# Graph-attention kernel on one core: where the lower tiles of two symmetric matrices are transposed

## The chip, the cores and the metric

One core of a Trainium2 chip runs the whole kernel. The metric is the device time of one execution in microseconds, median of several. Engines are named as the profile does: PE (TensorE), PEld (its weight loads), DVE (VectorE), ACT (ScalarE), POOL (GpSimd), SP (SyncE, which here only issues DMAs).

## The reference

For each of 8 batches x is [1024, 512] float32; adj is [1024, 1024], zeros and ones, one for all batches.

```
h = relu(layernorm(x))
z_l, z_g, v = h W_lang^T, h W_grav^T, h W_V^T
A_l = relu(cosine of rows of z_l) * (1 - I)
A_g = exp(-d2(rows of z_g) / (2 sigma^2)) * (1 - I)
K   = w * rowstochastic(A_l * adj) + (1 - w) * rowstochastic(A_g * adj)
out = x + (K v) W_O^T
```

A_l and A_g are symmetric; adj is not. So only tiles on and above the diagonal of A have to be computed, but each row of K needs the tiles below too.

## The kernel before, in words

T = 8 tiles of 128 rows. Matmuls run in float16 with every operand split in a high and a low half, three passes (PASSES) each. W_V and W_O are multiplied beforehand. m is L (language) or G (gravity).

One batch on PE goes through three stretches, in an order written out by hand (`order(last)`): the diagonal tiles ("diag"), the products v (8), the row vectors ("row"); then the 20 "off" pieces, the upper tiles of A row by row, up to four tiles (512 columns) in one piece; then nine steps s = 0 to 8, in which the z products of the next batch (16 pieces, two in each of steps 0 to 6, then one and one) alternate with `aggregate(s - 1)`, the product K v of one row of K. The last batch has no z and another order; its line numbers are the same ones.

The upper tiles lie in `tri` (float32, 36 tiles for L and 36 for G). DVE's `finish` (L839) writes them from the product banks, ACT's `exp_row` (L653) takes the exponential of each row of G. The tiles below the diagonal of row i are the tiles (j, i), j < i, transposed: PE's `raws(m, i)` transposes them with float32 identity matmuls (L920) into three product banks `raw_bank`, and DVE's `mask` multiplies them by the adjacency from there (L777), then the tiles on and above the diagonal from `tri` (L782), with the row sums as accumulators. Four small instructions (L788 to L791) make the row's scales `wr`; ACT scales the L part (`scale_language`, L644), DVE adds the G part (`combine`, L796). Then K's row is split in float16 high (`high_row`, ACT L640) and low (`low_row`, DVE L801), and SP sends both through a DMA transpose into `KT` (L413), which `aggregate` (L1077) reads. DVE adds x to the product (L906) and SP stores it (L367).

Rows 0 and 1 of K are made during the off pieces (`MASK_AT`, `SCALE_AT`, `COMBINE_AT`, `SPLIT0_AT`), row s + 2 in step s. There are three `mask_l` buffers, two `mask_g`, three `KT`, two rows of adjacency `adjm` (loaded by SP once `wr` of the row two before is there, L391; POOL then clears the diagonal, `clear_diagonal`, L500), and one product bank for `aggregate` in all batches but the last. `z` pieces go round four banks, each freed by DVE's low half (L676); ACT makes the high half (L525). POOL also does the layernorm's scalars of the next batch (L474 to L481).

Of the kernel before, what the change touches and what calls it, by code (L numbers as in the profile page):

```python
# [30 lines left out]
I32 = mybir.dt.int32  # L31
ALU = mybir.AluOpType
# [3 lines left out]
P = 128  # L36
# [12 lines left out]
def gnn_kernel(nc, x, adj, w_lang, w_grav, w_v, w_o, gate_logit, log_sigma, out):  # L49
# [6 lines left out]
    ROW_AT = [sum(T - r for r in range(i)) for i in range(T + 1)]  # L56
# [71 lines left out]
    MASK_AT = {5: (0, L), 7: (0, G), 9: (1, L), 11: (1, G)}  # L128
    SCALE_AT = {8: 0, 12: 1}
# [10 lines left out]
    with ExitStack() as ctx:  # L140
# [9 lines left out]
        colT_bank = kv_bank  # L150

# [9 lines left out]
        tri = sb("tri", [P, 2, ROW_AT[T] * P])  # L161
# [77 lines left out]
        corner_done, exp_ready = sem("corner_done"), sem("exp_ready")  # L239
        raw_full, raw_masked = sem("raw_full"), sem("raw_masked")  # L240
# [19 lines left out]
        def adj_turn(b, i):  # L260

            return (b * T + i) % AB, (b * T + i) // AB + 1

# [49 lines left out]
        def product_bank(i, last):  # L313

            return raw_bank[2] if last and i % 2 == 1 else kv_bank

        def tri_at(m, i, j, n):

            at = (ROW_AT[i] + j - i) * P
            return tri[:, m, at:at + n * P]  # L320
# [29 lines left out]
        def _(sp):  # L350
# [47 lines left out]
            def batch(b, last):  # L398
# [50 lines left out]
        def _(pool):  # L449
# [72 lines left out]
        def _(act):  # L522
# [55 lines left out]
            def batch(b, last):  # L578
# [10 lines left out]
                for kind, k in order(last)[DG:]:  # L589
# [19 lines left out]
                    if kind == "off" and ends_row(k):  # L609
                        exp_row(b, off_pieces[k][1])  # L610
                    if kind == "off" and k in SCALE_AT:
# [6 lines left out]
                for s in range(T + 1):  # L618

                    if s < T and not last:  # L620
                        if s > 0:
                            high_row(b, last, s)
# [3 lines left out]
                    for k in z_behind(s):  # L626
                        if not last:
                            high("z", b + 1, k, where["z", k][0])
                    if s + ahead < T:
                        scale_language(b, s + ahead)  # L630

            def high_row(b, last, i):
# [7 lines left out]
                nc.scalar.activation(kn_of[i % 2][:, HI, :], masked(L, i), ACT.Copy).then_inc(k_hi, 1)  # L640

# [20 lines left out]
        def _(dve):  # L662
# [100 lines left out]
            def mask(b, i, m, last):  # L763
# [8 lines left out]
                scalar, op = ((0.0, ALU.max), (1.0, ALU.min))[m]  # L772
                for piece, (pm, pi, j, n) in enumerate(raw_pieces):
                    if (pm, pi) == (m, i):

                        dve.wait_ge(raw_full, nth(RAW, b, piece))
# [26 lines left out]
            def batch(b, last):  # L803
# [114 lines left out]
        def _(pe):  # L918
# [82 lines left out]
            def batch(b, last_batch):  # L1001
# [7 lines left out]
                def raws(m, i):  # L1009

                    for piece, (pm, pi, j, n) in enumerate(raw_pieces):
                        if (pm, pi) == (m, i):
                            raw, before = raw_at(piece, last_batch)
                            if before is not None:
                                pe.wait_ge(raw_masked, nth(RAW, b, before))
# [9 lines left out]
                for kind, k in order(last_batch):  # L1025
# [25 lines left out]
                    if kind == "off":  # L1051
                        m, i, j, n = off_pieces[k]
                        gram(m, i, j, n, bank_[:, 0:n * P]).then_inc(full["off"], 1)
                        if k == RAW1_AT:
# [11 lines left out]
                def aggregate(i):  # L1066

                    turns = 2 if last_batch else 1
# [14 lines left out]
                for s in range(T + 1):  # L1083
# [3 lines left out]
                    if s < T:  # L1087
                        z_next(2 * s)
                        if s + ahead < T:
# [3 lines left out]
                    if s + ahead < T:  # L1093
# [30 lines left out]
```

## Time and profile before

| | |
|---|---|
| runs | 1313.92 us median of 3 (1311.89 to 1313.98) |
| profiled execution | 1311.93 us, span 1310.2 us |
| busy, share of the span | PE 98%, PEld 54%, DVE 61%, ACT 33%, POOL 12% |
| DMA, share of 16 engines | 41.6% (the one queue of SP) |
| chain that ended last | PE 85%, DVE 6%, ACT 3%, POOL 2%, DMA 1% |

The span is what the profiler saw of the execution; the time is that plus 1.7 us around it. A busy PE in this profile is one whose matmuls follow each other without a gap; starts of successive groups in the timeline tell what a group costs.

### The profile page before, as it was taken

Reading aid. Unit: us, or ns where it says so; the run is one execution under the profiler, and the core shown is the slowest. Engines: PE = TensorE matmul, PEld = TensorE weight load, DVE = VectorE, ACT = ScalarE, POOL = GpSimd, SP = SyncE. Lnnn points to the kernel's source line nnn. Section 1 sums busy time; section 2 is a strip of 40 time slices with the busy share of each in tenths; the row PEclk is TensorE's granted clock in tenths of the full one; section 3 lists DMA queues with packets and bytes.
Section 4 is the critical chain, followed back from the end, with each engine's and each line's share of the span. In section 5 each row is a group of like instructions: output and inputs, shape, how many; then the busy total and the mean of one; then the engine's idle time right before and its main releaser. Section 6 shows DMA issues by size and latency. Waiting matters only on the chain.

```text
span 1310.2 us, 20390 instructions
## 1 busy us (share of the span) xinstructions
PE 1290.2 (98%) x7995; PEld 709.1 (54%) x7995; DVE 802.4 (61%) x2134; ACT 431.5 (33%) x703; POOL 160.6 (12%) x409
## 2 busy tenths in 40 slices
PE   7999999999999999999999999999999999999998
PEld 4465554655546555555556465564554655546554
DVE  5456774467735676366862677536775367743685
ACT  4334331343214332152331533215332253322231
POOL 4112010210002101030000300112010120100000
PEclk9999999999999999999999999999999999999999
DMA  6015265334644345442554415534264243651147
GB/s 241 1 34 110 67 155 127 90 81 94 154 106 114 65 109 133 113 113 49 136 136 115 97 49 135 139 97 97 57 158 124 82 99 79 145 129 33 49 105 185
DMA packets 233599, 137.65 MB, mean 105 GB/s; under 512 B 198688, under 2 KB 198688, under 8 KB 233504
## 3 DMA queue, kind: packets, MB, share of 16 engines
q1 hardware_dynamic: 233504, 136.36, 41.6%
q8 instruction: 63, 1.03, 0.3%
q14 instruction: 32, 0.26, 0.1%
HBM read 71.30 MB, written 16.78 MB: 67 GB/s over the span
## 4 chain that ended last, share of the span: by engine, by line
PE 85%; DVE 6%; ACT 3%; POOL 2%; issue 2%; DMA 1%; POOLq 0%; SPq 0%; DVEq 0%
PE bank L933 57%; PE bank L1077 23%; PE bank L920 4%; DVE v L676 1%; ACT KT L530 1%; DVE stats L690 1%; POOL ln L476 1%; PE bank L979 1%; DVE kn L682 1%; ACT v L525 1%; DVE mask_g L811 1%; POOL ln L479 0%; ACT tri L585 0%; DMA tri<-in_L_gnn_W_O_dram 0%; POOL ln L478 0%
## 5 line engine op out<-in xcount | busy, mean ns | idle before, releaser
L933 PE MATMUL bank<-zT 128*128 128x128 f16 (+3 forms) x3456 | 381.2, 272 | 0.0
L933 PE MATMUL bank<-hT,W 128*128 128x512 f16 x1536 | 349.1, 379 | 0.0
L933 PEld LDWEIGHTS bank<-zT 128*128 128x128 f16 x3456 | 258.5, 98 | 119.9
L1077 PE MATMUL bank<-v,KT 128*128 128x512 f16 x1152 | 256.1, 379 | 0.0
L933 PEld LDWEIGHTS bank<-hT,W 128*128 128x128 f16 x1536 | 150.0, 98 | 168.5 <-issue 0.6
L1077 PEld LDWEIGHTS bank<-v,KT 128*128 128x128 f16 x1152 | 112.7, 98 | 128.9 <-issue 0.2
L933 PE MATMUL bank<-W,hT 128*128 128x512 f16 x768 | 170.4, 379 | 3.8 <-ACT rows L604 3.8
L525 ACT ACTIVATE zT<-bank 128x512 f16<-128x512 f32 x128 | 75.2, 593 | 293.3 <-PE bank L933 293.3
L676 DVE TENSOR_TENSOR zT<-bank,zT 128x512 f16<-128x512 f32 x128 | 88.2, 689 | 123.3 <-ACT zT L525 123.2
L839 DVE SCALAR_TENSOR_TENSOR tri<-bank,col,rows 128x512 f32<-128x512 f32 (+3 forms) x160 | 93.6, 589 | 78.2 <-PE bank L933 77.0
L500 POOL TENSOR_SCALAR_AFFINE_SELECT adjm<-adjm 128x128 f32<-128x128 f32 x64 | 49.8, 779 | 721.7 <-DMA adjm<-in_adj_dram 721.7
L644 ACT ACTIVATE mask_l<-mask_l,wr 128x1024 f32<-128x1024 f32 x64 | 73.5, 1148 | 169.3 <-DVE wr L791 169.3
L933 PEld LDWEIGHTS bank<-W,hT 128*128 128x128 f16 x768 | 73.5, 98 | 88.7 <-ACT rows L604 5.0
L796 DVE SCALAR_TENSOR_TENSOR mask_l<-mask_g,wr,mask_l 128x1024 f32<-128x1024 f32 x64 | 82.2, 1284 | 52.1 <-ACT mask_l L644 51.4
L653 ACT ACTIVATE tri<-tri,beta 128x1024 f32<-128x1024 f32 (+3 forms) x64 | 49.6, 775 | 189.3 <-DVE tri L839 189.2
L906 DVE SCALAR_TENSOR_TENSOR xr<-bank,vun,xr 128x512 f32<-128x512 f32 x64 | 47.9, 748 | 92.9 <-PE bank L1077 85.2
L1077 PE MATMUL bank<-v,rows 128*128 128x512 f16 x384 | 85.5, 379 | 1.1 <-DVE xr L906 1.1
L920 PE MATMUL bank<-ident,tri 128*128 128x128 f32 x496 | 72.9, 277 | 8.5 <-DMA tri<-in_L_gnn_W_O_dram 6.4
L920 PEld LDWEIGHTS bank<-ident,tri 128*128 128x128 f32 x496 | 61.8, 143 | 28.4 <-issue 6.7
L676 DVE TENSOR_TENSOR v<-bank,v 128x512 f16<-128x512 f32 x64 | 44.1, 690 | 49.0 <-ACT v L525 48.8
L530 ACT ACTIVATE KT<-KT,ln 128x512 f32<-128x512 f32 x56 | 45.5, 812 | 52.1 <-POOL ln L481 51.5
L1077 PEld LDWEIGHTS bank<-v,rows 128*128 128x128 f16 x384 | 37.5, 98 | 44.9 <-DVE xr L906 1.6
(102 smaller groups left out, 916.2 us busy)
## 6 DMA issues: line engine op xcount, KB each, us to landing
adjm<-in_adj_dram SPq DMA_DIRECT2D x64, 512.0 KB, 3.2
xr<-in_x_dram SPq DMA_DIRECT2D x64, 256.0 KB, 2.9
out_dram<-xr SPq DMA_DIRECT2D x64, 256.0 KB, 2.3
KT<-in_x_dram SPq DMA_DIRECT2D x56, 256.0 KB, 3.2
v<-in_x_dram SPq DMA_DIRECT2D x4, 512.0 KB, 12.0
tri<-in_L_gnn_W_O_dram SPq DMA_DIRECT2D x1, 1024.0 KB, 5.5
tri<-in_L_gnn_W_V_dram SPq DMA_DIRECT2D x1, 1024.0 KB, 8.2
tri<-in_L_gnn_W_lang_dram SPq DMA_DIRECT2D x1, 1024.0 KB, 11.2
```

Of the source, the lines that this page charges most:

```text
L500: nc.gpsimd.affine_select(out=d, in_=d, compare_op=ALU.not_equal, fill=0.0, base=0, pattern=[[-1, P]], channel_multiplier=1).then_inc(adj_ ...
L525: nc.scalar.activation(split_target(kind, k, HI), split_source(kind, where), ACT.Copy).then_inc(hi_ready[kind], 1)
L530: nc.scalar.activation(t, t, ACT.Relu, bias=ln[:, i, 3:4], scale=ln[:, i, 1:2]).then_inc(h_ready, 1)
L644: nc.scalar.activation(masked(L, i), masked(L, i), ACT.Copy, scale=wr[:, i % 2, L:L + 1]).then_inc(lscaled, 1)
L653: nc.scalar.activation(t, t, ACT.Exp, scale=beta[:, 0:1]).then_inc(exp_ready, 1)
L676: nc.vector.tensor_tensor(split_target(kind, k, LO), split_source(kind, where), split_target(kind, k, HI), ALU.subtract).then_inc(lo_ready ...
L796: nc.vector.scalar_tensor_tensor(masked(L, i), masked(G, i), wr[:, i % 2, G:G + 1], masked(L, i), ALU.mult, ALU.add).then_inc(k_ready, 1)
L839: return nc.vector.scalar_tensor_tensor(tri_at(m, i, j, n), src, col[:, m, i:i + 1], rows[:, m, j * P:(j + n) * P], op, op)
L906: nc.vector.scalar_tensor_tensor(xr[:, i % 2, :], product_bank(i, last)[:, :], vun[:, 0:1], xr[:, i % 2, :], ALU.mult, ALU.add).then_inc(o ...
L920: return nc.tensor.transpose(dst, src, ident[:, :])
L933: last = nc.tensor.matmul(dst, lhs(pl), rhs(pr), start=at == 0, stop=at == n - 1)
L1077: last = nc.tensor.matmul(product_bank(i, last_batch)[:, :], KT_of[i % KN][:, pl, j, :], v[:, pr, j, :], start=at == 0, stop=at == T * len ...
```

## The change

In all batches but the last the lower tiles no longer go through PE. For row i (1 to 7) and each m:

- POOL (`split_planes`) reads the column of tiles (j, i), j < i, of `tri` as 16-bit words and copies them into `plane`, the low words of all tiles first, then the high words: 2 i tiles of 128 x 128 16-bit values. `tri` gets another layout (`tile_at`), so that the first four tiles of a column have one step and go in one instruction; each further tile has its own.
- SP (`transpose_planes`) sends the planes through one DMA transpose into `planeT`.
- ACT (`merge_planes`) copies `planeT` word by word into the left i tiles of `mask_l` or `mask_g`.
- DVE's `mask` multiplies these by the adjacency in place, one instruction instead of one for each piece of up to four tiles.

Both `plane` and `planeT` have one buffer for each m: POOL waits for the transpose of the row before, the transpose waits for the merge of the row before. Merges of rows 1 and 2 stand at off pieces 6, 8, 14 and 16 (`MERGE_AT`), those of row s + 3 at the end of step s. On POOL `split_planes` of row i stands ahead of `clear_diagonal` of row i; on SP the planes' transposes of row s + 3 stand behind the K transposes of row s and the store of row s - 2.

`high_row` and `low_row` of row s + 1 move from the start of step s + 1 to step s, behind the second z piece. `aggregate` has four product banks in turn instead of one. The last batch stays as it was.

```diff
+    MERGE_AT = {6: (L, 1), 8: (G, 1), 14: (L, 2), 16: (G, 2)}
+        product_banks = {False: [kv_bank] + raw_bank[::-1], True: [kv_bank, raw_bank[2]]}
+        plane = sb("plane", [P, 2, 2 * (T - 1) * P], U16)
+        planeT = sb("planeT", [P, 2, 2 * (T - 1) * P], U16)
...
+                def transpose_planes(m, i):
+                    if i > 1:
+                        sp.wait_ge(merged[m], nth(T - 1, b, i - 2))
+                    sp.wait_ge(planes_ready[m], nth(T - 1, b, i - 1))
+                    sp.sem_inc(plane_begun, 1)
+                    sp.dma_start_transpose(planeT[:, m, 0:2 * i * P].rearrange("p (c n) -> p c n", n=P),
+                                           plane[:, m, 0:2 * i * P]).then_inc(plane_landed[m], 16)
                 for i in range(AB, 2 * AB):
+                    if not last:
+                        for m in (L, G):
+                            transpose_planes(m, i - 1)
                     load_adj(b, i)
...
-                    if s >= lag:
+                    if s >= lag and last:
                         store(b, s - lag)
...
                     if s < T:
                         transposes(s)
+                    if s >= lag and not last:
+                        store(b, s - lag)
+                    if not last and s + 3 < T:
+                        for m in (L, G):
+                            transpose_planes(m, s + 3)
...
+            def split_planes(b, m, i):
+                if i > 1:
+                    pool.wait_ge(plane_landed[m], 16 * nth(T - 1, b, i - 2))
+                if m == L:
+                    pool.wait_ge(off_done, nth(OFF, b, off_piece(L, i - 1, i)))
+                else:
+                    pool.wait_ge(exp_ready, nth(T, b, i - 1))
+                for j, n, words in column(m, i):
+                    ins = nc.gpsimd.tensor_copy(planes_of(plane, m, i)[:, :, j:j + n, :], words)
+                ins.then_inc(planes_ready[m], 1)
...
+                if not last:
+                    for m in (L, G):
+                        split_planes(b, m, 1)
                 for i in range(AB, T if last else T + AB):
+                    if not last and i < T:
+                        for m in (L, G):
+                            split_planes(b, m, i)
                     clear_diagonal(b, i)
...
                     if s < T and not last:
-                        if s > 0:
-                            high_row(b, last, s)
                         high("z", b + 1, 2 * s, where["z", 2 * s][0])
...
+                    if s + 1 < T and not last:
+                        high_row(b, last, s + 1)
                     if s + ahead < T:
                         scale_language(b, s + ahead)
+                    if s + 3 < T and not last:
+                        for m in (L, G):
+                            merge_planes(b, m, s + 3)
...
+            def merge_planes(b, m, i):
+                act.wait_ge(plane_landed[m], 16 * nth(T - 1, b, i - 1))
+                if m == L and i > 2:
+                    act.wait_ge(k_split, nth(T, b, i - 3))
+                if m == G and i > 1:
+                    act.wait_ge(k_ready, nth(T, b, i - 2))
+                nc.scalar.activation(halves(masked(m, i)[:, 0:i * P].bitcast(U16).rearrange("p (j f) -> p j f", j=i)),
+                                     planes_of(planeT, m, i), ACT.Copy).then_inc(merged[m], 1)
...
+                if i > 0 and not last:
+                    dve.wait_ge(merged[m], nth(T - 1, b, i - 1))
+                    nc.vector.scalar_tensor_tensor(masked(m, i)[:, 0:i * P], masked(m, i)[:, 0:i * P], scalar,
+                                                   row[:, 0:i * P], op, ALU.mult, accum_out=part[:, i, m, 0:1])
                 for piece, (pm, pi, j, n) in enumerate(raw_pieces):
-                    if (pm, pi) == (m, i):
+                    if (pm, pi) == (m, i) and last:
...
-                            if s > 0:
-                                low_row(b, s)
                             low("z", b + 1, 2 * s, where["z", 2 * s][0])
...
+                    if s + 1 < T and not last:
+                        low_row(b, s + 1)
                     if s + ahead < T and not last:
                         mask(b, s + ahead, G, last)
                         combine(b, s + ahead)
...
-                    turns = 2 if last_batch else 1
+                    turns = len(product_banks[last_batch])
...
-                        if s + ahead < T:
+                        if s + ahead < T and last_batch:
                             raws(L, s + ahead)
```

## Rows read from the trace of the kernel before

**Rows 1.** The page: busy time of PE, and the clock granted in 40 slices.
```profile
PE 1290.2 (98%) x7995; PEld 709.1 (54%) x7995; DVE 802.4 (61%) x2134; ACT 431.5 (33%) x703; POOL 160.6 (12%) x409
PEclk9999999999999999999999999999999999999999
```

**Rows 2.** The page: the chain that ended last, by engine.
```profile
PE 85%; DVE 6%; ACT 3%; POOL 2%; issue 2%; DMA 1%; POOLq 0%; SPq 0%; DVEq 0%
```

**Rows 3.** Waits of PE (releaser, us in total, times, longest).
```profile
PE bank L933 <- ACT rows L604: 3.8, 7, 0.5
PE bank L920 <- DVE mask_l L777: 1.2, 1, 1.2
PE bank L1077 <- DVE xr L906: 1.1, 1, 1.1
```

**Rows 4.** Timeline of PE: start, us, instructions; row 3, row 7, a step without transposes.
```profile
626.97 2.75 PE L933 MATMUL bank<-hT,W 128*128 128x512 f16 x12
637.98 2.75 PE L933 MATMUL bank<-hT,W 128*128 128x512 f16 x12
...
513.80 2.75 PE L933 MATMUL bank<-hT,W 128*128 128x512 f16 x12
516.39 0.93 PE L920 MATMUL bank<-ident,tri 128*128 128x128 f32 x7
...
525.69 5.34 PE L933 MATMUL bank<-hT,W 128*128 128x512 f16 x24
536.05 2.75 PE L933 MATMUL bank<-hT,W 128*128 128x512 f16 x12
```

**Rows 5.** Timeline of DVE in the steps (idle before and releaser in brackets).
```profile
641.35 0.75 DVE L906 SCALAR_TENSOR_TENSOR xr<-bank,vun,xr 128x512 f32<-128x512 f32 x1
648.87 1.28 DVE L796 SCALAR_TENSOR_TENSOR mask_l<-mask_g,wr,mask_l 128x1024 f32<-128x1024 f32 x1 [1.22 <-ACT mask_l L644]
650.07 0.75 DVE L906 SCALAR_TENSOR_TENSOR xr<-bank,vun,xr 128x512 f32<-128x512 f32 x1
650.74 1.22 DVE L801 TENSOR_TENSOR rows<-mask_l,rows 128x1024 f16<-128x1024 f32 x1
655.77 0.69 DVE L676 TENSOR_TENSOR zT<-bank,zT 128x512 f16<-128x512 f32 x1 [1.15 <-ACT zT L525]
```

**Rows 6.** Groups by form: ACT's exponentials, largest and smallest row, and z's high half.
```profile
L653 ACT ACTIVATE tri<-tri,beta 128x1024 f32<-128x1024 f32 x8 | 9.2, 1148 | 36.3 <-DVE tri L839 36.3
L653 ACT ACTIVATE tri<-tri,beta 128x128 f32<-128x128 f32 x8 | 3.2, 402 | 0.1
L525 ACT ACTIVATE zT<-bank 128x512 f16<-128x512 f32 x128 | 75.2, 593 | 293.3 <-PE bank L933 293.3
```

**Rows 7.** Groups by form: POOL's long instructions.
```profile
L489 POOL MEMSET spread<- 128x2048 bf16 x1 | 1.8, 1804 | 0.0
L492 POOL TENSOR_SCALAR_AFFINE_SELECT spread<-spread 128x2048 bf16<-128x2048 bf16 x3 | 6.0, 2006 | 0.8 <-POOL spread L492 0.5
```

**Rows 8.** POOL's clearing of the diagonal: its durations (ns, min/median/max), and two of them.
```profile
L500 POOL TENSOR_SCALAR_AFFINE_SELECT adjm<-adjm x64: 292/1026/1357, 38.5 to 1282.7; 128x128 f32<-128x128 f32 x64
...
607.53 0.29 POOL L500 TENSOR_SCALAR_AFFINE_SELECT adjm<-adjm 128x128 f32<-128x128 f32 x1 [18.46 <-DMA adjm<-in_adj_dram]
650.90 1.20 POOL L500 TENSOR_SCALAR_AFFINE_SELECT adjm<-adjm 128x128 f32<-128x128 f32 x1 [7.52 <-DMA adjm<-in_adj_dram]
```

**Rows 9.** Stretches: us, busy of PE, PEld, DVE, ACT, POOL, clock, DMA share, GB/s.
```profile
0.00:12.00 12.00, 4.79 (x19) 3.95 (x20) 1.20 (x5) 3.67 (x5) 1.39 (x14) 1.00 0.79 290
586.00:593.50 7.50, 7.50 (x42) 3.96 (x41) 5.21 (x11) 3.26 (x5) 2.31 (x8) 1.00 0.66 87
632.80:643.82 11.02, 11.02 (x57) 5.40 (x55) 9.67 (x21) 3.76 (x7) 1.32 (x2) 1.00 0.55 144
```

**Rows 10.** Timeline of SP's queue: K transposes and the adjacency load of one step.
```profile
651.30 2.65 SPq L413 DMA_TRANSPOSE KT<-rows  x2
...
658.58 0.33 SPq L391 DMA_DIRECT2D adjm<-in_adj_dram  x1
```

**Rows 11.** DMA issues: K transposes, count, median us from issue to landing.
```profile
KT<-kn SPq DMA_TRANSPOSE x48, 3.2
```

More of the change, by code:

```diff
@@ L31 @@
 I32 = mybir.dt.int32
+U16 = mybir.dt.uint16
 ALU = mybir.AluOpType
@@ L55, in gnn_kernel, with tile_at @@
     ZT = 2 * KC * HALF
-    ROW_AT = [sum(T - r for r in range(i)) for i in range(T + 1)]
+    TILES = T * (T + 1) // 2
+    def tile_at(i, j):
+        return T * i + j if i < T // 2 else T * T - (T + 1) * i + j
     off_pieces = []
@@ L160, in gnn_kernel @@
         v = sb("v", [P, 2, T, D], F16)
-        tri = sb("tri", [P, 2, ROW_AT[T] * P])
+        tri = sb("tri", [P, 2, TILES * P])
+        plane = sb("plane", [P, 2, 2 * (T - 1) * P], U16)
+        planeT = sb("planeT", [P, 2, 2 * (T - 1) * P], U16)
         mask_l = sb("mask_l", [P, 3, N])
@@ L239, in gnn_kernel @@
         corner_done, exp_ready = sem("corner_done"), sem("exp_ready")
+        planes_ready, plane_landed = [sem(f"planes_ready{m}") for m in (L, G)], [sem(f"plane_landed{m}") for m in (L, G)]
+        plane_begun, merged = sem("plane_begun"), [sem(f"merged{m}") for m in (L, G)]
         raw_full, raw_masked = sem("raw_full"), sem("raw_masked")
@@ L262, in adj_turn, with planes_of, halves, column @@
             return (b * T + i) % AB, (b * T + i) // AB + 1
+        def planes_of(buffer, m, i):
+            return buffer[:, m, 0:2 * i * P].rearrange("p (w j n) -> p w j n", w=2, j=i)
+        def halves(ap):
+            return ap.rearrange("p j (n w) -> p w j n", w=2)
+        def column(m, i):
+            t = tri[:, m, :].bitcast(U16).rearrange("p (t f) -> p t f", t=TILES)
+            n = min(i, T // 2)
+            groups = [(0, n, halves(t[:, i:i + T * (n - 1) + 1:T, :]))]
+            for j in range(T // 2, i):
+                groups.append((j, 1, halves(t[:, tile_at(j, i):tile_at(j, i) + 1, :])))
+            return groups
         def batch_of(kind, b):
@@ L313, in product_bank @@
         def product_bank(i, last):
-            return raw_bank[2] if last and i % 2 == 1 else kv_bank
+            return product_banks[last][i % len(product_banks[last])]
         def tri_at(m, i, j, n):
-            at = (ROW_AT[i] + j - i) * P
+            at = tile_at(i, j) * P
             return tri[:, m, at:at + n * P]
@@ L610, in batch @@
                         exp_row(b, off_pieces[k][1])
+                    if kind == "off" and k in MERGE_AT and not last:
+                        merge_planes(b, *MERGE_AT[k])
                     if kind == "off" and k in SCALE_AT:
@@ L772, in mask @@
                 scalar, op = ((0.0, ALU.max), (1.0, ALU.min))[m]
+                if i > 0 and not last:
+                    dve.wait_ge(merged[m], nth(T - 1, b, i - 1))
+                    nc.vector.scalar_tensor_tensor(masked(m, i)[:, 0:i * P], masked(m, i)[:, 0:i * P], scalar,
+                                                   row[:, 0:i * P], op, ALU.mult, accum_out=part[:, i, m, 0:1])
                 for piece, (pm, pi, j, n) in enumerate(raw_pieces):
-                    if (pm, pi) == (m, i):
-                        dve.wait_ge(raw_full, nth(RAW, b, piece))
+                    if (pm, pi) == (m, i) and last:
+                        dve.wait_ge(raw_full, piece + 1)
                         nc.vector.scalar_tensor_tensor(masked(m, i)[:, j * P:(j + n) * P], raw_at(piece, last)[0][:, 0:n * P], scalar,
@@ L1014, in raws @@
                             if before is not None:
-                                pe.wait_ge(raw_masked, nth(RAW, b, before))
+                                pe.wait_ge(raw_masked, before + 1)
                             if m == L:
@@ L1053, in batch @@
                         gram(m, i, j, n, bank_[:, 0:n * P]).then_inc(full["off"], 1)
-                        if k == RAW1_AT:
+                        if k == RAW1_AT and last_batch:
                             raws(L, 1)
@@ L1092, in batch @@
                         z_next(k)
-                    if s + ahead < T:
+                    if s + ahead < T and last_batch:
                         raws(G, s + ahead)
```

## The prediction

> **What bounds the kernel now.** I read the page's busy shares first: PE is busy 98% of the span, at the full granted clock in all 40 slices [rows 1]. The chain that ended last runs over PE for 85% of the span [rows 2], and the 6% of DVE and the rest are mostly the start, where weights are loaded and scaled. PE's own waits come next: they are a few us in the whole span; the largest that repeats is 0.5 us a batch before the row vectors, which the change leaves alone, and the two of 1.2 and 1.1 us are in the last batch, which stays too [rows 3]. So PE sets the time in every batch, and what leaves PE leaves the span, so long as nothing else becomes late. DVE is next (61%) and works mostly in the steps, where its time has to be read by the step and not by the share.
>
> **What is removed from PE.** The timeline gives the price of a transpose among matmuls better than its 277 ns duration, which overlaps its neighbours. A step of two z pieces and an aggregate, without transposes, lasts 536.05 - 525.69 = 10.36 us. The step of row 7, with 14 transposes, lasts 525.69 - 513.80 = 11.89, that of row 3, with 6, 637.98 - 626.97 = 11.01 [rows 4]. That is 1.53 / 14 = 0.109 and 0.65 / 6 = 0.108 us each. A batch has 2 x 28 = 56 of them, seven batches change: 392 x 0.109 = 42.7 us. Nothing is added to PE. Four product banks instead of one take away a wait that in these seven batches isn't there, so they count for nothing now; they give DVE more time for x + K v if it is late.
>
> **What is added, and where.** All of it lies off PE. What matters is the stretch of steps 0 to 5, now of 10.36 us each. The work of rows 1 to 3 falls in the off pieces or around step 0, where the pieces are small (rows 1 and 2) and DVE waits for PE; I take that at nothing, and if that cover is gone it is worth about 1 us a batch.
>
> DVE. In step time a full cycle of DVE, from one x + K v to the next, took 650.07 - 641.35 = 8.72 us when it had no idle time but the 1.22 us for ACT's scaling [rows 5]. The masks keep their elements; they read the left tiles from SBUF instead of PSUM, and rows 5 to 7 have one instruction fewer for each m (about 0.2 us less). The low half of K only changes its place: its high half is made on ACT while DVE does masks, so no new wait if ACT is on time. I keep 8.72.
>
> ACT. A merge of row i is one instruction of 256 i elements. The slope of ACT's instructions from 128 to 1024 columns is (1148 - 402) / 896 = 0.83 ns an element [rows 6]; nothing in the trace writes 16-bit values at every second place, so this is bounded by 0.83 and twice that, and I take 0.83, since both float16 and float32 outputs of ACT run near it. Both merges of row 7 are then 2 x 1792 x 0.83 + 0.4 = 3.4 us, row 6 2.9, row 5 2.5, row 4 2.1, row 3 1.7. They stand between the scaling of row s + 2 and the high half of the next z. From the end of the scaling DVE has combine and x + K v (2.0 us with its start), then needs that high half, which comes after the merges and 0.55 us more [rows 5, 6]. Its new wait is merges - 1.45: from 0.25 us in step 0 to 1.95 in step 4, so DVE's cycle goes 9.0, 9.4, 9.8, 10.2, 10.7 in steps 0 to 4 and 8.7 in step 5. That fits in 10.36 but for 0.3 us once. At twice the slope the row 7 cycle would be 14.1, and five steps some 8 us over.
>
> POOL. 2048 elements of 2 bytes took 1.80 us to write and 2.01 to read and write [rows 7], and 128 columns 0.29 when nothing held it [rows 8]: 0.89 ns an element and about 0.18 for each instruction. Row 7 is for each m one instruction of 1024 elements and three of 256, 2.3 us, so 4.6 us; row 6 3.8, row 5 3.0, row 4 2.2, together 13.6 us in steps 0 to 3 or 4. Bounds: this rate and twice that, some 25 us. POOL has room in time, since it otherwise clears one diagonal in a step.
>
> DVE against POOL. The clearing of a diagonal has the same work each time, yet 64 of them take 0.29 at the least, 1.03 in the median, 1.36 at most. That at 607.53 ran in a gap of DVE; that at 650.90 took 1.20 and ended as DVE's low half of K (650.74, 1.22 us, two inputs in SBUF) did [rows 5, 8]. So the two exclude each other in such instructions. By those rows POOL is the one held. Whether POOL, started first, holds DVE the same way no row shows, since POOL has nothing long beside DVE; I bound it by nothing and by POOL's whole 13.6 us a batch. DVE's instructions with two SBUF inputs (masks, combine, low half) fill 5 us of a 10.36 us step, so about half of POOL's time should hit one; I take 6 us, against 2.7 us of slack in DVE's cycles of steps 0 to 4. DVE ends some 3 to 4 us late, plus 1 to 2 that it is behind at step 0.
>
> The Trainium skill speaks against this part of the change: in "SBUF — State Buffer", section "Who interferes with whom", a DVE instruction with two SBUF inputs and a GpSimd instruction that reads SBUF lock each other out for a whole instruction, whichever came first. The trace agrees for the half of it that it shows. By that rule the 13.6 us bound is a real possibility, and it is the second rival below.
>
> SP and the DMA. A transpose of 128 x 1024 takes SP 1.3 us to issue and lands 3.2 us after [rows 10, 11]. Row 7's planes are 3.5 of these, so SP's step is 2.65 + 4.6 + about 1.5 for store, x and adjacency: 8.8 of 10.36. In the start, plain loads move 290 GB/s at a share of 0.79, so 367 GB/s at full share; a step moves 1.05 MB of plain loads and stores (2.9 us of all engines) within 0.55 x 11.02 = 6.1, which leaves 3.2 for two transposes, 1.6 each; in the stretch of h transposes 0.66 x 7.5 us moved 0.65 MB, 2.0 for a transpose [rows 9]. A step with row 7's planes then fills 6.1 + 3.5 x 1.6 = 11.7 us (13.1 at 2.0), row 6 10.9, row 5 10.1, row 4 9.3. The DMA is over a step for two steps, by 2 us in all (5 at the worse price), so the planes of row 7 land about 10 us after SP gets to step 4, just as ACT ends its scaling there. Close, but that is the tightest row, and mask of row 7 is only in step 5.
>
> **How late may DVE be?** The low half of K row s - 1 is now made in step s - 2, some 8 us in. SP sends it behind the adjacency load that waits for wr (about 10.5 us in), 2.65 us of issue and 3.2 of landing, behind planes up to 4 us more: there by 16 to 20 us, wanted by the aggregate at 2 x 10.36 + 5.2 = 25.9. So PE stands still once DVE is more than 6 to 10 us late. The z banks allow 16 us.
>
> **Sum.** With 5 us late there is no new PE wait: 1311.93 - 42.7 = 1269.2 for a profiled execution, and 2.0 more in the median of runs: **1271**.
>
> **Rivals.**
> First, *all is hidden* (the forecast): chance 0.66. 1267 to 1280, with up to 1.3 us of wait in each batch.
> Second, *the port*: DVE and POOL hold each other for POOL's whole time, at the rate taken. Late by 13.6 - 2.7 + 2 = 13 us against 6 to 10: 3 to 5 us of PE wait a batch, 7 x 4 = 28 us, 1299. Against it: half of the time in a step DVE doesn't do such instructions. With the milder forms between (1280 to 1305) 0.20.
> Third, *slower than before*: POOL's copies of every second 16-bit word run at 1.8 ns an element and hold DVE each time. 25 us in each batch, DVE late by 22 + 2 = 24, PE waits 14 us or more a batch: 1271 + 7 x 14 = 1369. It decides from 6.1 us of wait a batch on (42.7 / 7), so from DVE being 14 us late. For it: nothing in the trace steps over words. Or ACT's merges at twice the slope do the same by 8 us plus the port's 6. Chance 0.11.
> Fourth, *the planes' ring is late*: split, transpose, merge of one row each wait for the row before (one buffer), and a row takes POOL 4.6, landing 8 to 9 and merge 3.4 us, some 17 us over two steps of 20.7. With the DMA at 2.0 us a transpose row 7 is late by 2 to 4 us and ACT waits, with z's high half behind it: 7 x 1 to 2 us of PE, 1280 to 1285. Chance 0.03, the rest of it lies in the first.
>
> **How the numbers follow.** Range: the forecast's own 1267 to 1280, extended over the milder port cases to 1296; out of it are about 0.11 + 0.07 above and 0.02 below. A run of this kernel tells 0.2%, 2.6 us, from no change. Slower by more than that: 0.11. Within it: a wait of 5.7 to 6.5 us a batch, 0.03. Faster: 0.86.
>
> **What would show it.** Right: steps of 10.36 us on PE throughout, transposes L920 down by 392, waits of PE as before, POOL's copies at 1.1 us for 1024 elements, ACT's merges of row 7 at 1.7 us each, DVE waiting 1 to 2 us for z's high half behind ACT's merges in steps 3 and 4, DMA share from 42% to about 60%. Wrong: PE waiting at L1077 for the K transposes or at L933 for DVE's low half of z, masks of more than 1.3 us for 1024 columns (then it is the port), POOL's copies of 2 us or more, or ACT idle ahead of the merges in wait for planes.

## The result, and the profile after

The changed kernel takes 1295.46 us (median of 4 runs, 1290.94 to 1296.38) against 1313.95 before: ratio 0.9856, 95% interval 0.9831 to 0.9881. It is faster by 18.5 us where 42.9 had been forecast. The profiled execution is the fastest of the four, 1290.94 us.

The page of the changed kernel, busy times:

```profile
span 1289.2 us, 20019 instructions
...
PE 1254.0 (97%) x7603; PEld 664.1 (52%) x7603; DVE 830.5 (64%) x2050; ACT 543.9 (42%) x801; POOL 283.7 (22%) x591
...
q1 hardware_dynamic: 336992, 162.06, 55.1%
...
PE 46%; DVE 26%; ACT 13%; issue 8%; DMA 3%; POOL 3%; SPq 1%; POOLq 0%; ACTq 0%; DVEq 0%
```

PE has 392 instructions fewer and 36 us less busy time, as against [rows 1]. But the span fell by 21.0 us only, and the chain that ended last, which ran over PE for 85% of the span [rows 2], now goes over DVE and ACT for 39%. PE's waits, which answer to [rows 3]:

```profile
PE bank L1159 <- DMA KT<-kn: 14.1, 7, 3.0
...
PE bank L1015 <- ACT rows L667: 4.4, 7, 0.9
...
PE bank L1002 <- DVE mask_l L859: 1.3, 1, 1.3
...
PE bank L1159 <- DVE xr L988: 0.9, 1, 0.9
...
PE bank L1159 <- DMA rows<-rows: 0.4, 1, 0.4
```

There is one new wait, once in each of the seven changed batches: an aggregate waits 1.5 to 3.0 us for the DMA transposes of its row of K. PE's timeline shows which (one batch, then the end of another):

```profile
662.78 5.34 PE L1015 MATMUL bank<-hT,W 128*128 128x512 f16 x24
667.96 5.34 PE L1159 MATMUL bank<-v,KT 128*128 128x512 f16 x24
673.14 5.34 PE L1015 MATMUL bank<-hT,W 128*128 128x512 f16 x24
678.32 5.34 PE L1159 MATMUL bank<-v,rows 128*128 128x512 f16 x24
683.50 2.75 PE L1015 MATMUL bank<-hT,W 128*128 128x512 f16 x12
687.86 5.34 PE L1159 MATMUL bank<-v,KT 128*128 128x512 f16 x24 [1.61 <-DMA KT<-kn]
...
218.89 7.03 PE L1159 MATMUL bank<-v,KT 128*128 128x512 f16 x24 [3.01 <-DMA KT<-kn]
```

Steps 5 and 6 are 10.36 us (662.78, 673.14, 683.50), like the step without transposes in [rows 4]. The wait is in step 7, which has only one z piece ahead of the aggregate of row 6. At 218.89 the 24 matmuls take 7.03 us instead of 5.34: PE's clock had fallen. The granted clock of the stretches around it (columns as in [rows 9]):

```profile
210.00:220.00 10.00, 6.99 (x31) 2.87 (x29) 7.89 (x16) 3.66 (x5) 0.97 (x1) 0.95 0.60 132
220.00:230.00 10.00, 10.00 (x42) 4.30 (x41) 1.44 (x2) 0.60 (x1) 0.00 (x0) 0.88 0.60 161
230.00:240.00 10.00, 10.00 (x135) 8.04 (x132) 1.79 (x10) 1.57 (x8) 0.00 (x0) 1.00 0.35 124
```

So part of the first two stretches ran at the lower level of 1.2 GHz and the rest at 2.4. Three of the seven waits, those of 3.0, 2.4 and 2.0 us, are followed by such an aggregate. The books close: against a span of 1268.0 in which neither occurs (e2, below), 21.2 us are missing; 14.5 us are waits for K transposes (14.1 + 0.4), 3 x 1.69 = 5.1 the lower clock, 0.4 the row vectors, and the rest, 1.2 us, is about the 0.16 us by which successive groups' records overlap and which goes lost at each wait. The median lies 4.5 us above the profiled execution. The lower clock explains only part of that: the mean clock was 0.996 in the profiled execution and 0.995, 0.996 and 0.992 in the three slower ones, so one of them was 4.4 us slower at the same clock. There is no trace of those runs; longer waits would do it, but that is not shown.

DVE, ACT, SP and POOL around this wait, from the timelines of the changed kernel, one engine after the other:

```profile
672.69 0.75 DVE L988 SCALAR_TENSOR_TENSOR xr<-bank,vun,xr 128x512 f32<-128x512 f32 x1
676.08 0.69 DVE L754 TENSOR_TENSOR zT<-bank,zT 128x512 f16<-128x512 f32 x1 [2.64 <-ACT zT L588]
678.51 1.22 DVE L883 TENSOR_TENSOR kn<-mask_l,kn 128x1024 f16<-128x1024 f32 x1
681.58 0.16 DVE L873 TENSOR_TENSOR wr<-deg,wk 128x2 f32<-128x2 f32 x1
684.16 0.75 DVE L988 SCALAR_TENSOR_TENSOR xr<-bank,vun,xr 128x512 f32<-128x512 f32 x1
...
671.36 2.20 ACT L717 ACTIVATE mask_l<-planeT 128x1792 uint16<-128x1792 uint16 x1
673.43 2.18 ACT L717 ACTIVATE mask_g<-planeT 128x1792 uint16<-128x1792 uint16 x1
...
681.77 0.33 SPq L419 DMA_DIRECT2D adjm<-in_adj_dram  x1
682.21 3.12 SPq L441 DMA_TRANSPOSE KT<-kn  x2
...
656.38 5.92 POOL L560 COPY plane<-tri 128x1024 uint16<-128x1024 uint16 x8 [4.31 <-DMA planeT<-plane]
```

Read it backwards from the aggregate at 687.86. Its transposes leave SP at 682.21 to 685.33. Their data were ready at 679.7 (low half, 678.51 + 1.22), but SP stood at the adjacency load, which waits for `wr` (681.74). The low half itself is late: the z pieces of DVE's step were on PE at 662.8 to 668.0, and DVE took them up at 676. One of its cycles lasts 684.16 - 672.69 = 11.5 us against PE's 10.36; the four cycles from 640.0 on are 10.6, 11.4, 10.7 and 11.5. In this one DVE waited 2.64 us for z's high half, which stood behind 4.3 us of merges on ACT. POOL's copies sit on the cycles before, and DVE's instructions stretch there (next section). K transposes also land later: 4.2 us in the median after their issue, against 3.2 [rows 11]. They now leave right behind the load of 512 KB of adjacency.

### The profile page after: what moved, and what is told of

It is laid out like the page before. It is cut to its first block, busy times and chain, and to the rows that moved or that the text cites. A ratio compares the mean times of both kernels' runs of the same rounds, so it can differ in the third digit from the quotient of the medians.

```text
span 1289.2 us, 20019 instructions
## 1 busy us (share of the span) xinstructions
PE 1254.0 (97%) x7603; PEld 664.1 (52%) x7603; DVE 830.5 (64%) x2050; ACT 543.9 (42%) x801; POOL 283.7 (22%) x591
## 4 chain that ended last, share of the span: by engine, by line
PE 46%; DVE 26%; ACT 13%; issue 8%; DMA 3%; POOL 3%; SPq 1%; POOLq 0%; ACTq 0%; DVEq 0%
PE bank L1015 36%; PE bank L1159 8%; ACT mask_g L717 4%; ACT mask_l L717 4%; DVE mask_g L853 3%; DVE zT L754 3%; DVE mask_g L864 2%; DVE mask_l L853 2%; DMA KT<-kn 2%; DVE rows L883 2%; DVE kn L883 2%; DVE mask_l L864 2%; DVE v L754 2%; ACT KT L593 1%; DVE deg L871 1%
## 5 line engine op out<-in xcount | busy, mean ns | idle before, releaser
L1015 PE MATMUL bank<-hT,W 128*128 128x512 f16 x1536 | 341.1, 379 | 0.0
L1159 PE MATMUL bank<-v,KT 128*128 128x512 f16 x1152 | 261.2, 384 | 14.2 <-DMA KT<-kn 14.1
L560 POOL COPY plane<-tri 128x256 uint16<-128x256 uint16 (+3 forms) x182 | 145.6, 833 | 264.5 <-DMA planeT<-plane 176.3
L588 ACT ACTIVATE zT<-bank 128x512 f16<-128x512 f32 x128 | 70.1, 580 | 111.0 <-PE bank L1015 111.0
L545 POOL TENSOR_SCALAR_AFFINE_SELECT adjm<-adjm 128x128 f32<-128x128 f32 x64 | 27.0, 422 | 373.4 <-DMA adjm<-in_adj_dram 364.8
L717 ACT ACTIVATE mask_l<-planeT 128x256 uint16<-128x256 uint16 (+6 forms) x49 | 65.8, 1343 | 0.4 <-DMA planeT<-plane 0.4
L648 ACT ACTIVATE tri<-bank 128x128 f32<-128x128 f32 x128 | 25.1, 283 | 96.1 <-PE bank L1015 96.1
```

Of the source, the lines that this page charges most:

```text
L560: ins = nc.gpsimd.tensor_copy(planes_of(plane, m, i)[:, :, j:j + n, :], words)
L588: nc.scalar.activation(split_target(kind, k, HI), split_source(kind, where), ACT.Copy).then_inc(hi_ready[kind], 1)
L717: nc.scalar.activation(halves(masked(m, i)[:, 0:i * P].bitcast(U16).rearrange("p (j f) -> p j f", j=i)), planes_of(planeT, m, i), ACT.Copy ...
L1015: last = nc.tensor.matmul(dst, lhs(pl), rhs(pr), start=at == 0, stop=at == n - 1)
L1159: last = nc.tensor.matmul(product_bank(i, last_batch)[:, :], KT_of[i % KN][:, pl, j, :], v[:, pr, j, :], start=at == 0, stop=at == T * len ...
```

## The experiments

Theories. A: the new wait comes of DVE's lateness plus SP's order (K transposes behind a load that waits for `wr`), in the short step 7. B: POOL's copies lock DVE out, and that alone is the lateness. C: the DMA engines are full. D: the ring of one plane buffer is late.

**e1: K transposes ahead of the adjacency load.**

```diff
-                    if s < T:
+                    if s < T and (last or not 0 < s < T - 1):
                         transposes(s)
...
                     if not last and s + 2 * AB < T + AB:
+                        transposes(s + 1)
                         load_adj(b, s + 2 * AB)
```

> Changed kernel with one edit on SP: in steps 0 to 5 the K transposes of row s + 1 are issued ahead of the adjacency load that waits for wr. In the changed kernel PE stands still once a batch (1.5 to 3.0 us, 14.1 us in all) for the K transposes of row 6, and in three batches its clock falls after it. Theory A (SP's order, with two short steps at the end): the low half of row 6 is done about 2 us before wr of row 7, so the transposes leave 2.0 to 2.5 us earlier and aren't beside the adjacency load; the wait falls under 0.5 us a batch, no clock loss, time 1270 to 1275. Theory B (DVE is too late because POOL holds the port, order makes no difference): 1288 or more, wait of over 1 us a batch stays. Theory C (the DMA engines are full, the transposes only land later): issue earlier by 2 us, landing earlier by under 1 us, time 1283 or more.

Measured 1276.96 us, ratio 0.9715 (0.9701 to 0.9730), clock 1.000: 18.5 us less than the changed kernel. The wait for row 6 is gone; what is left is a smaller one in step 8, PE's waits:

```profile
PE bank L1160 <- DMA KT<-rows: 4.8, 7, 1.1
```

The time is 2 us above what theory A gave, because row 7 becomes late next: its low half is done at 681.09 in e1's trace and its transposes leave SP at 681.27, for an aggregate that PE could have begun at 685.0. The transposes of K also land after 3.2 us again, as before the change, though the DMA's share is 55% as in the changed kernel: the later landing came of the place behind the adjacency load. B and C, in the form "order makes no difference", fall.

**e2: the L merge ahead of the scaling.**

```diff
+                    if s + 3 < T and not last:
+                        merge_planes(b, L, s + 3)
                     if s + ahead < T:
                         scale_language(b, s + ahead)
                     if s + 3 < T and not last:
-                        for m in (L, G):
-                            merge_planes(b, m, s + 3)
+                        merge_planes(b, G, s + 3)
```

> Changed kernel with one edit on ACT: the L planes of row s + 3 are merged ahead of the scaling of row s + 2, in the 4 to 5 us in which ACT waits for wr; the G planes stay behind it. SP as in the changed kernel. Theory A (ACT's merges ahead of z's high half make DVE late by about 1 us in each of four steps): DVE's wait for z's high half (0.9, 1.3, 1.9, 2.6 us in steps 1 to 4) falls by 1.3 to 2.2 us each, DVE's cycles to 10.0 or less, K's row 6 is there in time: 1270 to 1276. Theory D (the planes' ring is late, ACT waits for the landing): ACT idles before the L merges past wr, the scaling moves back by 1 us or more, and the time stays at 1290 to 1297.

Measured 1270.63 us, ratio 0.9670 (0.9656 to 0.9684), clock 1.000. No aggregate of a changed batch waits. ACT's timeline in the step of row 7's merge:

```profile
653.21 2.21 ACT L718 ACTIVATE mask_l<-planeT 128x1792 uint16<-128x1792 uint16 x1 [4.02 <-DMA planeT<-plane]
655.30 1.12 ACT L723 ACTIVATE mask_l<-mask_l,wr 128x1024 f32<-128x1024 f32 x1
656.32 2.21 ACT L718 ACTIVATE mask_g<-planeT 128x1792 uint16<-128x1792 uint16 x1
658.40 1.05 ACT L588 ACTIVATE zT<-bank 128x512 f16<-128x512 f32 x2
```

Half of the merge has moved from between the scaling and z's high half into time in which ACT had waited. ACT does wait for the planes to land, and for some of that the scaling is late (DVE waits up to 4.4 us for it instead of 1.2), as D expected; but the step still shrinks. This is the forecast's 1271. It also speaks against C: the five steps in which the planes move, columns as in [rows 9], have the DMA engines full and PE without a wait.

```profile
618.91:660.35 41.44, 41.44 (x193) 18.79 (x192) 31.33 (x67) 25.61 (x25) 15.40 (x23) 1.00 1.03 216
```

**e3: both edits.**

> Both edits, K transposes ahead of the adjacency load and the L merge ahead of the scaling. Theory A: nothing is left to win beyond either alone, PE has no new wait: 1269 to 1273. Theories B and C: 1280 or more.

Measured 1270.49 us, ratio 0.9669 (0.9655 to 0.9684): nothing beyond e2. PE's waits are those of e2, and none for K transposes is left to win.

**e4: POOL copies only the first tile of each row's planes** (lower tiles of K partly left out).

```diff
-                    ins = nc.gpsimd.tensor_copy(planes_of(plane, m, i)[:, :, j:j + n, :], words)
+                    if j == 0:
+                        ins = nc.gpsimd.tensor_copy(planes_of(plane, m, i)[:, :, 0:1, :], words[:, :, 0:1, :])
```

> Changed kernel in which POOL copies only the first tile of each row's planes (the other tiles' planes stay zero, so K lacks parts of its lower tiles); everything else as it was, transposes and merges in full. POOL's copies fall from 146 us to about 40 us in all. Theory B (the port): DVE's cycles in steps 0 to 4 lose the 0.4 to 1.0 us each by which they exceeded their parts, some 3 us a batch by row 6, and the wait of 2 us goes: 1270 to 1276. If the port is worth under 1 us a batch (theory A alone): 1284 to 1292.

Measured 1271.21 us, ratio 0.9677 (0.9661 to 0.9693), clock 1.000. Busy times of e4, POOL and DVE in one line:

```profile
PE 1247.6 (98%) x7603; PEld 663.3 (52%) x7603; DVE 804.2 (63%) x2050; ACT 544.0 (43%) x801; POOL 195.3 (15%) x508
```

DVE runs the same 2050 instructions in 804.2 us, and in the changed kernel in 830.5: 26.3 us, or 3.8 us a batch, is DVE held by the copies that e4 leaves out. Where it happens, DVE's timeline in the changed kernel:

```profile
624.95 1.25 DVE L853 SCALAR_TENSOR_TENSOR mask_g<-mask_g,adjm 128x256 f32<-128x256 f32 x1
...
646.77 0.82 DVE L871 TENSOR_SCALAR deg<-deg 128x2 f32<-128x2 f32 x1
...
656.97 1.38 DVE L864 SCALAR_TENSOR_TENSOR mask_g<-tri,adjm 128x384 f32<-128x384 f32 x1
```

and POOL's beside it:

```profile
622.89 1.06 POOL L560 COPY plane<-tri 128x1024 uint16<-128x1024 uint16 x1 [12.30 <-DMA planeT<-plane]
624.12 1.81 POOL L560 COPY plane<-tri 128x1024 uint16<-128x1024 uint16 x1 [0.17 <-DMA planeT<-plane]
```

A mask of 256 columns, 0.42 us elsewhere, takes 1.25 and ends 0.27 us after POOL's copy (626.20 against 625.93); the copy itself, 1.06 us when free, took 1.81, since it began while DVE's low half of K was running (until 625.04). So each holds the other. Even a `tensor_scalar` on two columns is held: 0.38 us in the mean over 64 and 1.03 at most, against 0.17 before the change. The two engines' exclusion ("the port" below) takes 3.8 us a batch, and taking that away alone brings the full gain, as moving half of the merges (e2) does. With shorter copies the planes are also ready earlier, but that gives nothing here: ACT waited only 0.4 us in all for planes in the changed kernel.

**e5: one product bank** (`product_banks = {False: [kv_bank], ...}`).

> Changed kernel with one product bank for the aggregates, as before the change. The prediction gave the four banks nothing. In the changed kernel's trace the aggregates of rows 1 to 5 start 3.9, 4.1, 5.1, 5.5 and 6.6 us before DVE has read the product of the row before, so one bank must make PE wait up to 6.6 us a batch by row 5, in the place of the 2.0 us wait and of the clock loss: 4 to 5 us a batch more, 1315 to 1328 us, waits of PE at the aggregates for DVE's x + K v. If the banks are worth nothing: 1290 to 1297.

Measured 1326.69 us, ratio 1.0102 (1.0082 to 1.0121). Waits of PE:

```profile
PE bank L1159 <- DVE xr L988: 38.2, 18, 4.9
```

The mean clock is 0.985 over the span, so by estimate the lower level costs 0.015 x 1322.5 = 20 us on top of 38 (a little much: the span is 54.5 us over e2's). The four banks are worth 31 us: with one the whole change would be a loss of 1%.

**e6: POOL makes each copy twice** (the first into a buffer that nobody reads).

```diff
+                    nc.gpsimd.tensor_copy(planes_of(plane_more, m, i)[:, :, j:j + n, :], words)
                     ins = nc.gpsimd.tensor_copy(planes_of(plane, m, i)[:, :, j:j + n, :], words)
```

> Changed kernel in which POOL makes each plane copy twice, the first time to a buffer that nobody reads. Doubles the time in which POOL reads SBUF, at the same rate and form: the bound from above of the prediction (POOL at half the rate). POOL's share alone would not matter (22% busy). Port theory: DVE another 3 us late a batch, and the planes of row 7 are ready about 5 us later and ACT's merges with them: 3 to 8 us of wait a batch more, 1315 to 1350. If the copies hold only POOL itself and the ring had room: under 1300.

Measured 1314.59 us, ratio 1.0009 (0.9994 to 1.0024): the gain is gone, just under the low end of what the port theory gave. DVE's busy time is 863.3 us, another 4.7 us a batch; 33 us of waits for K transposes in place of 14.5. This is near the prediction's third rival, though not the same: twice the copies at the measured rate, and not one copy at half of it. Twice POOL's copying costs all the gain and does not make the kernel slower.

**e7: the split of K back at the start of the next step** (`high_row(b, last, s)` and `low_row(b, s)` again ahead of z's halves).

> Changed kernel with the float16 split of K's row s + 1 put back to the start of step s + 1, on ACT and DVE; SP's order as it is. Theory A: K's low half of row 6 is done at about 685.5 instead of 679.7 in the batch looked at, and the transposes leave 4 us later than now, so the wait grows by 3.5 to 4.5 us a batch: 1318 to 1330, waits of PE for the K transposes, in part at row 5 too. If the K transposes are held by SP's adjacency load alone: 1295 to 1305.

Measured 1313.37 us, ratio 1.0001 (0.9992 to 1.0011). The waits are as foreseen at rows 5 and 6, 34.7 us in all; the time is 5 us under the expectation. ACT now waits 19 us for planes as well, which come behind K's transposes on SP (0.4 us in the changed kernel). Splitting K a step ahead is worth 18 us.

**e8: half of the planes' transposes** (only the high words are sent; low words of K's lower tiles stay zero).

```diff
-                    sp.dma_start_transpose(planeT[:, m, 0:2 * i * P].rearrange("p (c n) -> p c n", n=P),
-                                           plane[:, m, 0:2 * i * P]).then_inc(plane_landed[m], 16)
+                    sp.dma_start_transpose(planeT[:, m, i * P:2 * i * P].rearrange("p (c n) -> p c n", n=P),
+                                           plane[:, m, i * P:2 * i * P]).then_inc(plane_landed[m], 16)
```

> Changed kernel in which SP sends only the high words' half of each plane through the transpose (the low words of K's lower tiles are zero; POOL and ACT do all their work). Takes away half of the transposes' added DMA time and half of their issuing time on SP. Theory A (DVE's lateness and the place of the K transposes behind the adjacency load): nothing in it waits for the planes' DMA, under 1 us a batch: 1286 to 1296. Theory C (the DMA engines are full, 55% of the span and 80 to 100% in the steps): K's transposes land sooner, 1270 to 1280.

Measured 1312.99 us, ratio 0.9994 (0.9983 to 1.0005): slower than the changed kernel, which no theory had. The DMA did get lighter: planes land in 2.7 us instead of 3.8, and DMA's share in five steps is 0.75 instead of 0.95. The same stretch in both, changed kernel first:

```profile
631.70:673.14 41.44, 41.44 (x194) 18.78 (x193) 31.84 (x68) 22.02 (x22) 14.84 (x22) 1.00 0.95 202
```

```profile
639.20:680.64 41.44, 41.44 (x193) 18.78 (x192) 31.92 (x66) 20.19 (x21) 15.22 (x22) 1.00 0.75 159
```

Yet K's transposes still landed in 4.1 to 4.4 us, and DVE was busy 844.9 us in all. PE waits 24.2 us for K transposes and 2.9 for x + K v, and the clock of 0.990 costs by estimate 13 us. C falls: K transposes land no sooner from emptier engines. What the earlier landing changes is when POOL starts to copy: in the batch of the two stretches the copies of rows 4 to 7 start 6.1, 18.3, 31.9 and 40.5 us after step 0 began on PE, against 6.7, 19.3, 30.4 and 40.2 in the changed kernel.

**e9: e8 with e4's short copies.**

> The half-sized plane transposes of e8 together with e4's short POOL copies (only the first tile's planes; the rest of K's lower tiles is left out). e8 alone came out at 1313, above the changed kernel, with DVE's busy time 844.9 us against 830.5 and, in e4, 804.2. Port theory: the shorter transposes only let POOL start its copies at another moment, where more of them meet DVE's instructions with two inputs in SBUF; without the long copies the time is that of e4, 1270 to 1274, DVE busy 802 to 806 us. If the half transposes cost by themselves (smaller or offset tiles, SP's order): 1285 or more.

Measured 1272.55 us, ratio 0.9682 (0.9667 to 0.9696), DVE busy 808.2 us, 2 us over the expectation. So the half transposes cost next to nothing by themselves (1.3 us over e4, within the spread of the runs); e8's 40 us more came with POOL's long copies, which held DVE for (844.9 - 808.2) / 7 = 5.2 us a batch, against 3.8 in the changed kernel. That the moved starts are what makes it 5.2 is the likely reason; no run moves the starts alone.

**e10: e2 with one product bank.**

> e2 (L merge ahead of the scaling) with one product bank. In e2's trace the aggregates of rows 1 to 5 start 3.0, 3.7, 2.8, 3.2 and 2.3 us before DVE has read the product of the row before. If the banks are needed even with DVE on time (its place for x + K v is the end of the step): up to 3.7 us a batch and some clock loss, 1295 to 1308. If four banks were only of use while DVE is late: 1270 to 1276.

Measured 1309.44 us, ratio 0.9964 (0.9952 to 0.9975). That is 1.4 us over the upper end of the first case. Waits of PE for DVE's x + K v are 24.4 us in 9 places, and the clock of 0.988 costs by estimate 0.012 x 1307.2 = 16 us more. The banks are needed also when K's rows are there in time, since DVE reads the product at the end of its cycle.

**e11: e2 with the split of K put back.**

> e2 with the float16 split of K put back to the start of the next step. e2's low half of row 6 is done at 662.6 and would be done at about 669; transposes then land at 674.5, where the aggregate wants them at 673.3; row 5's land at about 665.3 for 665.5. So 1 to 2 us of wait a batch: 1277 to 1286. If e2 has room for the later split: 1270 to 1273.

Measured 1331.61 us, ratio 1.0129 (1.0112 to 1.0146): 46 us over the expectation, and worse than e7, though it has e2's edit more. ACT's timeline says why, then SP's:

```profile
689.46 2.20 ACT L718 ACTIVATE mask_l<-planeT 128x1792 uint16<-128x1792 uint16 x1 [8.35 <-DMA planeT<-plane]
691.54 1.12 ACT L723 ACTIVATE mask_l<-mask_l,wr 128x1024 f32<-128x1024 f32 x1
```

```profile
680.25 2.61 SPq L441 DMA_TRANSPOSE KT<-kn  x2
682.92 0.57 SPq L395 DMA_DIRECT2D out_dram<-xr  x1
683.61 3.93 SPq L458 DMA_TRANSPOSE planeT<-plane  x2
```

SP sends K's transposes ahead of the planes, so a late split holds the planes too; ACT, with the L merge now ahead of the scaling, waits 8.35 us for them, and DVE 6.84 us for the scaling. My expectation moved the K transposes alone and left out what stands behind them on SP. The merge may go ahead of the scaling only if the split is early.

**e12: e2 with POOL's copies made twice.**

> e2 with POOL's copies made twice (the first to a buffer nobody reads), to see how much room the better order has. e2 has K's row 6 about 4 us before it is wanted; doubling the copies cost DVE 32.8 us of busy time over the changed kernel (4.7 us a batch) and puts the planes of row 7 back by about 5 us. Just over the room: 0 to 2 us of wait a batch, 1271 to 1290. If the order has no room left: 1290 or more.

Measured 1295.72 us, ratio 0.9864 (0.9849 to 0.9879): this is the second case, no room left for so much. The waits for K transposes are 20.3 us. The better order has room for what POOL does now, but not for twice of it, which costs 25 us; it is still 19 us ahead of e6.

## Why the prediction was right and wrong

Right: what leaves PE. 392 transposes at 0.109 us are 42.7 us; e2 and e3, which have the same instructions, reach 1270.6 and 1270.5 for a forecast of 1271.0, and steps 1 to 6 of PE are 10.36 us each. The direction, the place of the danger (DVE's lateness, then the K transposes), and the exclusion of DVE and POOL were there. The measured time lies inside the range, at its upper end, but that is in part luck: it is the time of the second rival's milder part, while DVE lost less to POOL (3.8 us a batch) than the forecast itself had taken (6). The gain is 18.5 us where 42.9 was forecast.

The step that failed is "How late may DVE be?", and the lateness of 5 us that it was held against: both counted every step of PE as 10.36 us, and two of those that matter are shorter.

- DVE's lateness: step 0. It was forecast at 5 us and measured about 9: the low half of row 6 ended at 679.7, where 8 us into its step would be 670.8. Step 0 has no aggregate, so it lasts half of a step on PE, while DVE has a full cycle of work in it. In the changed kernel, PE and then DVE (its first z piece of steps 0 and 1):

```profile
616.16 10.52 PE L1015 MATMUL bank<-hT,W 128*128 128x512 f16 x48
626.52 5.34 PE L1159 MATMUL bank<-v,KT 128*128 128x512 f16 x24
...
621.16 0.68 DVE L754 TENSOR_TENSOR zT<-bank,zT 128x512 f16<-128x512 f32 x1
...
631.40 0.69 DVE L754 TENSOR_TENSOR zT<-bank,zT 128x512 f16<-128x512 f32 x1 [1.02 <-ACT zT L588]
```

  The 48 matmuls are the z pieces of steps 0 and 1, so step 0 takes (626.52 - 616.16) / 2 = 5.18 us on PE, and DVE's cycle takes 631.40 - 621.16 = 10.24. DVE falls 5.1 us behind there (5.1 to 5.7 in each of the seven batches), which is more than half of its lateness; over steps 1 to 4 it loses 3.2 us more. The prediction gave DVE "2.7 us of slack in DVE's cycles of steps 0 to 4". With its own cycles, 49.1 us in all, against 5.18 + 4 x 10.36 = 46.6 us of PE there is none: DVE is 2.5 us behind, and with the 6 for POOL and the 1 to 2 at step 0 the lateness is 9.5 to 10.5. No run changes step 0; this is read from the timelines.
- The deadline: step 7. The prediction set K row s - 1 against two full steps and a bit, 25.9 us after the start of step s - 2. But step 7 has one z piece, as the kernel's text tells. Row 6 is made in step 5 and wanted at 662.78 + 23.3 = 686.1. The deadline is 2.6 us nearer, so the room was 3.4 to 7.4 us instead of 6 to 10. The runs bear that out: with the low half of row 6 about 4.7 us late (e2) or 6.2 us (e4) by the same count, in one batch of each, PE does not wait for it, with 9 us it does.
- ACT's merges: 2.20 us for 1792 elements against 1.34 for 1024, that is 1.12 ns an element where 0.83 was taken from ACT's exponentials. It was inside the bounds (0.83 to twice that) but the taken value was the lower end. The lines in the changed kernel:

```profile
L717 ACT ACTIVATE mask_l<-planeT 128x1792 uint16<-128x1792 uint16 x7 | 15.4, 2202 | 0.0
...
L717 ACT ACTIVATE mask_l<-planeT 128x1024 uint16<-128x1024 uint16 x7 | 9.4, 1342 | 0.0
```

  DVE's wait for z's high half behind them, at the end of steps 0 to 4, was 1.0, 0.9, 1.3, 1.9 and 2.6 us, 7.8 in all, where 5.4 had been worked out.
- The port. Taken 6 us, bounds 0 to 13.6; measured 3.8 us a batch (e4), and 5.2 in e8 (against e9). This size was on the safe side and made up for ACT's, so that DVE's five cycles, 54.9 us, came out as foreseen (49.1 + 6); what was wrong is PE's side. POOL's own rate was right: 1.06 us for a free copy of 1024 elements, against the 1.1 foreseen. The rule of the Trainium skill that was cited ("SBUF — State Buffer", "Who interferes with whom") holds for both directions in these traces (a copy of 1.81 us and a mask of 1.25, above).
- The clock. The prediction had a wait of PE cost its own length. Here three of seven waits were followed by 1.7 us of lower clock; with one bank the clock adds by estimate half again to the waits (20 on 38 us).
- The four product banks, which "count for nothing now": wrong outright. It was judged by the waits of before, in which the steps were longer. With PE's steps at 10.36 us DVE reads a product after the next aggregate has begun, and the banks are worth 31 us (e5), 39 us in the better order (e10).

SP's adjacency load ahead of the K transposes was in the prediction (10.5 us in) as a fact and not as something to change; it holds them for 2 to 2.5 us and makes them land 1 us later (4.2 against 3.2 us), more than the wait at row 6, which is gone without it (e1). The DMA's share rose from 42 to 55%, where 60 had been foreseen, and is not what bounds (e8). The ring of single buffers held in the changed kernel: ACT waited 0.4 us in all for planes.

Three smaller slips changed nothing in the forecast. The chain's 15% off PE is not mostly the start: between 150 and 1150 us of the kernel before, PE still has only 88% of it, while PE is busy all the time. The row 7 cycle at twice ACT's slope is 8.72 + 6.35 - 1.45 = 13.6 us and not 14.1. And 13 us late against 6 to 10 gives waits of 3 to 7 us, not 3 to 5.

## What to carry to other kernels

When work leaves the engine that bounds, every other deadline comes nearer by the same amount: list for each of its waits how far ahead the data are made, and use the short steps of the schedule (here the first, without an aggregate, and the last ones, with one piece instead of two), not the usual one. Add up the lateness of the helper engine over the whole stretch: here 5.1 us came in step 0 and 3.2 us over the next four steps. Each of three edits brings back most or all of the 24.5 us that were missing: a queue's order 18.5 (e1), a merge moved into idle time 24.8 (e2), POOL's copies left out 24.3 (e4, which is no longer the same computation). Look, on an in-order queue or engine, for an instruction that waits for a late event ahead of one whose data are ready; e2's order with four banks (1270.6 us, 3.3% under the kernel before) is the version to keep.

## What was unexpected of the hardware

- POOL and DVE exclude each other in both directions, for whole instructions: POOL's copy of 1024 16-bit elements takes 1.06 us free and 1.81 behind DVE, a mask of 256 columns 0.42 free and 1.25 behind POOL, and a `tensor_scalar` of two columns up to 1.03 in the changed kernel (0.17 before it).
- Halving the transposes' DMA work made the kernel 17.5 us slower (e8), and cost next to nothing, 1.3 us, when POOL's copies were short (e9 against e4).
- A DMA transpose of K landed after 3.2 us in the median, but after 4.2 where it left right behind the 512 KB load of adjacency; half the planes' transposes made no difference to that (4.1 in e8), another order on the queue did (3.2 in e1).
- ACT's copy from contiguous 16-bit values to every second 16-bit place takes 1.12 ns an element, against 0.83 for float32 exponentials in place.
- PE's granted clock fell to its lower level after single waits of 2.0 to 3.0 us in an otherwise dense stretch (24 matmuls in 7.03 us instead of 5.34), and not after those of 1.5 to 1.9 us in the same execution. The length of the wait alone does not settle it. In e6, PE at the aggregate of row 6 in two batches:

```profile
857.06 7.03 PE L1161 MATMUL bank<-v,KT 128*128 128x512 f16 x24 [2.58 <-DMA KT<-kn]
...
542.21 5.34 PE L1161 MATMUL bank<-v,KT 128*128 128x512 f16 x24 [2.92 <-DMA KT<-kn]
```
